# A state-space block on one core: 192 output channels split as 128 plus 64 per sequence, two decay buffers back to PSUM, both ends rearranged

## The edit

The outputs of `gcn`, `mamba_out` and `gate_pe` become one tile of 128 rows x 512 tokens, and one in which rows 0 to 63 are channels 128 to 191 of the first sequence and rows 64 to 127 the same channels of the second (256 columns). So `xg`, `xmb` and `gate` are 128 x 768 instead of 96 x 1024, weights and biases are loaded to fit, and the output bias is a product of its own. `SPARE` keeps steps 13 and 16 alone. The last three graph products of a block no longer run over into the next block. `state_sum` comes first in its step where it closes a group of eight. The output stage, its root and its variance come a step later. The first block's front and its transfers are reordered, and the last block's fuse and affine go from GpSimd to VectorE.

```diff
-SPARE = (5, 8, 13, 16)
-GCN_AT = {16: 4, 17: 1, 18: 4, 19: 2, 21: 2, 22: 3, 23: 3}
-GCN_TAIL = 19
+SPARE = (13, 16)
+GCN_AT = {16: 4, 17: 1, 18: 4, 19: 2, 21: 3, 22: 4, 23: 4}
...
-        xg = carve(KP, KT, BT)
-        xmb = carve(KP + 1, KT, BT)
+        xg = carve(P, BT + SEQ)
+        xmb = carve(P, BT + SEQ)
...
+        part = lambda m: (slice(0, BT), slice(BT, BT + SEQ))[m]
...
             spread_bc(sp, 0, 0)
-            body_sp(sp, 0, 0)
+            for f in range(DT3):
+                store(sp, 0, f)
+                if f < 2:
+                    spread(sp, 0, f)
+            for q in range(2, QS):
+                spread(sp, 0, q)
+            spread_bc(sp, 1, 1)
...
-            nc.gpsimd.tensor_tensor(xg, xg, xmb[0:KP], ALU.subtract).then_inc(diff.sem, 1)
+            nc.gpsimd.tensor_tensor(xg, xg, xmb, ALU.subtract).then_inc(diff.sem, 1)
...
-                if back and k == 19:
+                if back and k == 20:
                     root_o(gp, i - 1)
...
             yz_gp(gp, NB - 1, 1, 1)
-            diff_gp(gp, NB - 1)
-            fuse_gp(gp, NB - 1)
             root_o(gp, NB - 1)
-            for n in range(3):
-                tail_gp(gp, NB - 1, n)
...
-                last = nc.tensor.matmul(ps[0:KP, 7, :], wconv[0:rows, r, m * KP:(m + 1) * KP],
-                                        xnT[j][0:rows, k, :, tap:tap + SEQ], start=(r == 0), stop=(r == CPROD - 1))
+                flags = dict(start=(r == 0), stop=(r == CPROD - 1))
+                if m == 0:
+                    last = nc.tensor.matmul(ps[:, 7, :], wconv[0:rows, r, 0:P], xnT[j][0:rows, k, :, tap:tap + SEQ],
+                                            **flags)
+                else:
+                    for h in range(SPB):
+                        last = nc.tensor.matmul(ps[LOW * h:LOW * (h + 1), 7, 0:SEQ], wconv[0:rows, r, P:D],
+                                                xnT[j][0:rows, k, h, tap:tap + SEQ], **flags)
...
+            if m == 0:
+
+                for h, (w, x) in enumerate(ops):
+                    if h == 1:
+                        last.then_inc(gt_rows.sem, 1)
+                        pe.wait_ge(gt_rows.sem, gt_rows.at(i))
+                    nc.tensor.matmul(ps[:, 7, :], w[:, 0, 0:P], x[:, part(0)], start=(h == 0), stop=False)
+                    for n, (w, x) in enumerate(ops):
+                        last = nc.tensor.matmul(ps[:, 7, cols(h)], w[half(h), 1, 0:P], x[half(h), part(1)],
+                                                start=False, stop=(h == 1 and n == 1))
...
             for t in range(TPB):
-                for k in range(KT):
-                    last = nc.tensor.matmul(tile_in(5, t), xmb[0:KP + k, k, t * P:(t + 1) * P], wout[0:KP + k, k, :],
-                                            start=(k == 0), stop=(k == KT - 1))
+                h, at = t // 2, BT + t % 2 * P
+                rows = slice(LOW * h, LOW * (h + 1))
+                nc.tensor.matmul(tile_in(5, t), ones[:, :], b1row[:, :], start=True, stop=False)
+                nc.tensor.matmul(tile_in(5, t), xmb[:, t * P:(t + 1) * P], wout[:, 0, :], start=False, stop=False)
+                last = nc.tensor.matmul(tile_in(5, t), xmb[rows, at:at + P], wout[rows, 1, :], start=False, stop=True)
...
             for k in range(STEPS):
+                last_of_tile = k % (2 * GROUPS) == 2 * GROUPS - 1
+                if last_of_tile:
+                    state_sum(pe, i, k)
                 if k == 0:
                     z_proj(pe, i, j, 2)
                 if back:
-                    if k == 0:
-                        gcn(pe, i - 1, 1 - j, GCN_TAIL, GCN_TAIL + 1)
-                    if k == 1:
-                        gcn(pe, i - 1, 1 - j, GCN_TAIL + 1, 2 * CPROD)
...
-                state_sum(pe, i, k)
+                if not last_of_tile:
+                    state_sum(pe, i, k)
...
-            nc.scalar.activation(xg[:, m, :], ps[0:KP, 7, :], ACT.Identity, bias=xgb[:, m:m + 1])\
+            nc.scalar.activation(xg[:, part(m)], ps[:, 7, part(0) if m == 0 else slice(0, SEQ)], ACT.Identity,
+                                 bias=xgb[:, m:m + 1])\
                 .then_inc(gcn_kept.sem, 1)
...
+        def fuse_dve(dve, i):
+
+            for ev in (mo_kept, gcn_kept, gt_ready):
+                dve.wait_ge(ev.sem, ev.at(i))
+            V.tensor_tensor(xg, xg, xmb, ALU.subtract).then_inc(diff.sem, 1)
...
+        def tail_dve(dve, i):
+
+            dve.wait_ge(on_o.sem, on_o.at(i))
+            V.tensor_tensor(o, o, n2w.unsqueeze(1).broadcast_to([P, TPB, D]), ALU.mult).then_inc(tail_o.sem, 1)
...
+                if back and k == 18:
+                    out_dve(dve, i - 1, front)
                 if k not in ON_POOL:
                     product_dve(dve, i, j, k)
...
-                    if k == 17:
-                        out_dve(dve, i - 1, front)
```

More of the change, by code:

```diff
@@ L179, in build @@
         wmo = sb("wmo", [P, DT3, D])
-        wgg = sb("wgg", [KP, KT, D])
-        wgm = sb("wgm", [KP, KT, D])
-        wout = sb("wout", [KP + 1, KT, D])
+        wgg = sb("wgg", [P, KT, D])
+        wgm = sb("wgm", [P, KT, D])
+        wout = sb("wout", [P, KT, D])
         fold = sb("fold", [P, 32])
@@ L185, in build @@
         n1w, n1b = vc[:, 38:40], vc[:, 40:42]
-        gcb, cvb = vc[0:KP, 4:6], vc[0:KP, 6:8]
-        ggb, gmb = vc[0:KP, 8:10], vc[0:KP, 10:12]
+        gcb, cvb = vc[:, 4:6], vc[:, 6:8]
+        ggb, gmb = vc[:, 8:10], vc[:, 10:12]
         cw = vc[:, 12:24].rearrange("p (a b) -> p a b", b=CTAPS)
         cb, dskip = vc[:, 24:27], vc[:, 30:33]
-        xgb, gateb = vc[0:KP, 34:36], vc[0:KP, 36:38]
+        xgb, gateb = vc[:, 34:36], vc[:, 36:38]
         nega = sb("nega", [P, 2 * QS * GROUPS])
@@ L345, in build @@
         wgcn = flat(hb[0])[:, 0:2 * D].rearrange("p (k f) -> p k f", k=2)
-        gate = xnC.rearrange("p t f -> p (t f)")[0:KP, :].rearrange("p (k t) -> p k t", k=KT)
+        gate = xnC.rearrange("p t f -> p (t f)")[:, 0:BT + SEQ]
+        part = lambda m: (slice(0, BT), slice(BT, BT + SEQ))[m]
         o = xnC.rearrange("p t f -> p (t f)")[:, 0:TPB * D].rearrange("p (t f) -> p t f", t=TPB)
@@ L408, in build @@
         mo_kept = event("mamba_out_kept", KT)
+        gt_rows = event("gate_low_rows_summed")
         gt_ready = event("gate_ready", KT)
@@ L639, in _ @@
             sp.dma_start(vc[:, 38:42], d["norm1"]).then_inc(s_wc, 16)
-            for dst, name in ((wconv, "wconv"), (wxp, "wxp"), (wmo, "wmo"), (wgg, "wgg"), (wgm, "wgm")):
+            for dst, name in ((wconv, "wconv"), (wxp, "wxp"), (wmo, "wmo")):
                 sp.dma_start(dst[:, :, :], d[name]).then_inc(s_wc, 16)
-            sp.dma_start(wout[0:KP, :, :], d["wout"]).then_inc(s_wc, 16)
-            sp.dma_start(wout[KP:KP + 1, 1, :], d["outb"].rearrange("(o f) -> o f", o=1)).then_inc(s_wc, 16)
+            for dst, name in ((wgg, "wgg"), (wgm, "wgm"), (wout, "wout")):
+                sp.dma_start(dst[0:KP, 0, :], d[name][:, 0, :]).then_inc(s_wc, 16)
+                sp.dma_start(dst[KP:P, 0, :], d[name][0:P - KP, 1, :]).then_inc(s_wc, 16)
+                for h in range(2):
+                    sp.dma_start(dst[LOW * h:LOW * (h + 1), 1, :], d[name][P - KP:KP, 1, :]).then_inc(s_wc, 16)
             sp.dma_start(wdt[0:RANK, :], d["wdt"]).then_inc(s_wc, 16)
@@ L649, in _ @@
             sp.dma_start(fold[:, :], d["pick"][0:32, :].unsqueeze(1).broadcast_to([32, 4, 32])).then_inc(s_wc, 16)
-            sp.dma_start(vc[0:KP, 4:12], d["vc_fm"]).then_inc(s_wc, 16)
+            for rows, c, src in ((slice(0, KP), 4, d["vc_fm"][:, 0::2]), (slice(KP, P), 4, d["vc_fm"][0:P - KP, 1::2]),
+                                 (slice(0, LOW), 5, d["vc_fm"][P - KP:KP, 1::2]),
+                                 (slice(LOW, P), 5, d["vc_fm"][P - KP:KP, 1::2])):
+                sp.dma_start(vc[rows, c:12:2], src, allow_slow_non_contiguous=True).then_inc(s_wc, 16)
             sp.dma_start(vc[:, 12:33], d["vc_ch"]).then_inc(s_wc, 16)
@@ L664, in _ @@
             sp.sem_inc(s_alone, 1)
-            sp.wait_ge(s_wc, 16 * 44)
+            sp.wait_ge(s_wc, 16 * 55)
             sp.sem_inc(s_alone, 1)
@@ L671, in _ @@
                 sp.dma_start(dst, d[name].partition_broadcast(P)).then_inc(s_wc2, 16)
+            sp.dma_start(b1row[:, :], d["outb"].rearrange("(o f) -> o f", o=1)).then_inc(s_wc2, 16)
             spread_bc(sp, 0, 0)
-            body_sp(sp, 0, 0)
+            for f in range(DT3):
[5 more added lines that the diff above has]
+            spread_bc(sp, 1, 1)
             with sp.Fori(0, NB // 2 - 1) as ii:
@@ L846, in fuse_gp @@
             gp.wait_ge(fuse.sem, fuse.at(i, 1))
-            nc.gpsimd.tensor_tensor(xmb[0:KP], gate, xmb[0:KP], ALU.add).then_inc(fuse.sem, 1)
+            nc.gpsimd.tensor_tensor(xmb, gate, xmb, ALU.add).then_inc(fuse.sem, 1)
         def u_gp(gp, i, j, f):
@@ L1281, in mamba_out @@
             for k in range(DT3):
```

(69 more changed lines are left out.)

## The computation

```python
xn = layernorm(x)
x_gcn = xn @ gcn_w + gcn_b + conv7(xn)                 # 192 -> 192, seven taps
xm, z = split(xn @ m_in_w)                             # 384 channels each
xm = silu(causal_conv4(xm))
dt, B, C = split(xm @ m_xproj_w)
dt = softplus(dt @ m_dt_w + m_dt_b)
h[t] = exp(dt * A) * h[t-1] + dt * B * xm              # 384 channels x 16 states
y = (sum over states of h * C + D * xm) * silu(z)
x_mamba = y @ m_out_w                                  # 384 -> 192
gate = sigmoid(x_gcn @ gate_gcn_w + x_mamba @ gate_mamba_w + biases)
fused = gate * x_gcn + (1 - gate) * x_mamba
out = layernorm(fused @ out_w + out_b + x)
```

## Where the time went without the edit

| what | before |
|---|---|
| median of three runs | 3369.89 us (3367.42 to 3370.56) |
| profiled execution, its span | 3367.34 us, 3365.4 us |
| 1500 to 2300 us, inside the touched stage: PE busy | 676.99 us |
| DVE busy | 679.29 us |
| ACT busy | 538.44 us |
| POOL busy | 712.09 us |
| granted TensorE clock there | 0.91 |

### Profiler output for the unedited kernel

The page is one execution under the profiler, slowest core; times in us unless marked ns, Lnnn a source line. Parts: engine busy times, 40 slices in busy tenths (PEclk is TensorE's granted clock), DMA queues, the critical chain, the costliest instruction groups (busy, mean ns, idle before and its releaser), DMA issues. The chain is left out here.

```text
span 3365.4 us, 48904 instructions
## 1 busy us (share of the span) xinstructions
PE 2788.3 (83%) x13980; PEld 1708.6 (51%) x13981; DVE 1857.8 (55%) x2953; ACT 1560.0 (46%) x3453; POOL 1984.5 (59%) x1101
## 2 busy tenths in 40 slices
PE   3579999965988888888888888887646499999998
PEld 3457777631232332223322223232235499999998
DVE  2323332216988878888888888888647611111111
ACT  1212222225766666666676766766423233333332
POOL 5401111107889888888989889898648723323333
PEclk9859999976989989889899898998855599999999
DMA  4400000012333322333223332233023377777775
GB/s 118 111 16 15 14 14 14 5 43 93 105 108 102 101 93 77 107 105 107 86 75 105 107 107 95 76 106 108 25 99 101 109 172 163 163 160 164 163 160 118
DMA packets 169122, 320.32 MB, mean 95 GB/s; under 512 B 27716, under 2 KB 108189, under 8 KB 168774
## 3 DMA queue, kind: packets, MB, share of 16 engines
q1 hardware_dynamic: 140230, 286.95, 28.5%
q0 software_dynamic: 28800, 32.40, 5.3%
HBM read 247.28 MB, written 59.49 MB: 91 GB/s over the span
## 5 line engine op out<-in xcount | busy, mean ns | idle before, releaser
L819 POOL TENSOR_TENSOR arena<-arena 128x1024 f32<-128x1024 f32 x336 | 844.1, 2530 | 21.2 <-DMA arena<-u_scratch 18.8
L1970 DVE TENSOR_TENSOR_SCAN ps<-ps,arena 128x1024 f32<-128x1024 f32 x320 | 731.4, 2286 | 105.4 <-ACT ps L1532 78.0
L1532 ACT ACTIVATE ps<-arena,nega 128x255 f32<-128x255 f32 x1280 | 528.7, 458 | 13.1 <-DMA arena<-dt_scratch 13.1
L749 POOL DMA_INDIRECT out_dram<-arena x136 | 212.0, 1559 | 466.2 <-DMA out_dram<-arena 235.1
L1319 PE MATMUL ps<-arena,fold 128*32 128x256 f32 x3072 | 269.7, 429 | 218.8 <-DVE arena L1978 109.4
L1978 DVE TENSOR_TENSOR arena<-ps,arena 128x1024 f32<-128x1024 f32 x320 | 391.7, 1224 | 10.6
L1005 PE MATMUL ps<-arena 96*128 96x128 f32 x3264 | 388.9, 276 | 0.0
L1005 PEld LDWEIGHTS ps<-arena 96*128 96x128 f32 x3264 | 384.7, 193 | 0.0
L1261 PE MATMUL ps<-arena,wconv 128*96 128x512 f32 (+1 forms) x704 | 367.7, 651 | 2.0 <-ACT arena L1621 2.0
L1319 PEld LDWEIGHTS ps<-arena,fold 128*32 128x32 f32 x3072 | 64.4, 113 | 523.7 <-DVE arena L1978 238.9
L1467 ACT ACTIVATE arena<-ps 128x768 f32<-128x768 f32 x136 | 110.3, 811 | 454.2 <-PE ps L1005 454.2
(11 more groups left out here) (260 smaller groups left out, 4252.8 us busy)
## 6 DMA issues: line engine op xcount, KB each, us to landing
arena<-w_dram SPq DMA_DIRECT2D x136, 576.0 KB, 4.7
arena<-dt_scratch SPq DMA_DIRECT2D x96, 512.0 KB, 3.8
arena<-u_scratch SPq DMA_DIRECT2D x96, 512.0 KB, 5.1
arena<-bc_scratch SPq DMA_DIRECT2D x120, 256.0 KB, 3.7
arena<-slots_scratch SPq DMA_DIRECT2D x136, 97.0 KB, 3.4
dt_scratch<-arena SPq DMA_DIRECT2D x96, 128.0 KB
u_scratch<-arena SPq DMA_DIRECT2D x96, 128.0 KB
out_dram<-H SPq DMA_DIRECT2D x16, 384.0 KB, 2.6
```

The costliest lines, as they stand in the source:

```text
L749: gp.indirect_dma_start(out=out, out_offset=bass.IndirectOffsetOnAxis(ap=tok_s[j], axis=0), in_=ys[j], in_offset=None, compute_op=ALU.add) ...
L819: nc.gpsimd.tensor_tensor(quarters(hb[k % HRING]), quarters(ub[q % 2]), state_row(Bb[j][m], k), ALU.mult)\
L1532: last = nc.scalar.activation(quarter(buf, s)[:, 1:SEQ], quarter(dtb[q % 2], s)[:, 1:SEQ], ACT.Exp, scale=nega[:, c:c + 1])
L1970: V.tensor_tensor_scan(out=buf if k in ON_POOL else da, data0=da, data1=buf, initial=0.0, op0=ALU.mult, op1=ALU.add).then_inc(scan.sem, 1)
```

## Forecast, written ahead of the run

VectorE's scan chain was taken to pace the blocks: 3.0, 1.5 and 1.7 us make 6.2 us a block, 85% kept as 5.3 us in 16 blocks, 85 us, plus about 10 us: 3275 us, range 3230 to 3328.

## Timing with the edit

The kernel needs nearly the same time, 0.22% less.

The changed kernel takes 3361.78 us (median of 17 runs, 3350.5 to 3366.72) where the kernel before took 3369.55 us (17 runs): a ratio of 0.9978, interval 0.9971 to 0.9986. That is 8 us, not 95.

The account below looks back on a forecast made before the run.

Parts of the forecast that it names:

- The scan chain on VectorE paces the blocks: Mamba stage: no engine is full; VectorE's scan chain sets the 103.8 us block, so its idle time is what counts.
- The early state sum gives 3.0 us a block: Mamba blocks: issuing the tile-closing state sum ahead of the step's other TensorE work removes 3.0 of VectorE's 3.5 us wait.
- the wait for the decays: Mamba blocks: VectorE waits 5.9 us a block for ScalarE's decays; the prediction left this whole.
- The output stage comes a scan later, against four extra small bias products: about 1.5 us gained: Mamba output projection: one scan later (2.29 us), less four small bias products, gains about 1.5 us a block.
- Two of four scans read PSUM, 1.7 us: VectorE scans in mamba blocks: two of four read PSUM instead of SBUF, 2.29 for 3.14 us, gaining 1.7 us a block.
- The fuse operations shrink, 1.8 us: GpSimd in mamba blocks: three fuse operations go from 1024 to 768 columns, a quarter of 2.36 us each, 1.8 us.
- TensorE gains too, column groups overlap: TensorE: column groups overlap, eight matmuls in 0.64 us; no separate gain was put in the sum.
- About 10 us at the ends: Start and last block: earlier start plus last fuse and affine moved from GpSimd to VectorE give about 10 us more.
- the wait for y: Mamba blocks: VectorE waits 3.5 us a block for a state sum at y; 3.0 us of it was counted as gain.

## Looking back

### Why the prediction was wrong

The main cause of the small gain: the output stage, on the path, became 6 us a block longer, and ate what the rest of the change saves. With its bias product left out the kernel took 3275.3 us, with its 24 passes only reordered 3309.9 us, against 3361.8 us for the change and 3369.6 us before.

The prediction gave 3275 us (3230 to 3328), from 5.3 us a block in 16 blocks and 10 us at the ends. Blocks between 1500 and 2300 us, in us: "period" is from VectorE's reading of one output stage to that of the next, GpSimd's work its busy time over the blocks in the stretch (scans / 24), "rest" what is left of the period.

| kernel | period | GpSimd's work | output stage | rest |
|---|---|---|---|---|
| before | 104.1 | 92.4 | 3.6 | 8.1 |
| changed | 104.8 | 88.6 | 9.6 | 6.6 |
| changed, no bias product | 98.9 | 87.9 | 4.2 | 6.8 |
| changed, TensorE filled | 102.4 | 88.4 | 7.4 | 6.6 |
| changed, passes by rows | 102.3 | 88.6 | 6.8 | 6.9 |
| no bias product, four SBUF decays | 101.4 | 90.7 | 5.3 | 5.4 |
| no bias product, late state sum | 99.2 | 88.2 | 4.2 | 6.8 |
| before, early state sum | 105.8 | 93.4 | 5.3 | 7.1 |

- "The scan chain on VectorE paces the blocks": not borne out. In all eight kernels the period is GpSimd's work, plus the output stage, plus some 5 to 8 us; with VectorE's work in place of GpSimd's the rest runs from 6 to 13 us. The two do not add because GpSimd stands still in the stage: it is busy for 8.64 of the 8.72 us of one. But TensorE starts the stage only after GpSimd's product of step 16, VectorE stands at its result, and the root and the affine that follow on GpSimd wait for what comes of it: 46.9 us of waiting between 1500 and 2300 us, for 10.2 before the change and 14.1 without the bias product. That GpSimd sets the pace is read from this table; no run made GpSimd alone faster.
- "The early state sum gives 3.0 us a block": wrong, and the step that misled most in kind. The wait was real, 27.1 us in 800, and it vanished. But alone in the kernel before it made the time 3380.7 us for 3368.9, as the waits for the decays and for the output stage grew by 47.5 us. Taking it out of the kernel without bias product changed nothing (ratio 0.9736 for 0.9733): there the wait for the decays and two slower SBUF scans give all of it back.
- "The output stage comes a scan later, against four extra small bias products: about 1.5 us gained": wrong, and by far the largest. VectorE's wait for it rose from 30.8 to 47.2 us in the stretch. The failure is in the price of the bias products, not in the later scan: with the bias product left out VectorE waits 15.6 us in eight blocks for a stage of 4.2 us, where it waited 30.8 us in seven for one of 3.6 us (what the later scan is worth in time was not tried alone). From 3.6 to 9.6 us, the 6.0 us are by the rows: four products more at 0.36 us, 1.4 us; twelve changes between 1, 128 and 64 rows at 0.52 - 0.36 = 0.16 us, 1.9 us; and the rest, 2.7 us, is the time at half clock (9.6 - 12 x 0.52 = 3.4 us, and 3.6 - 2.88 = 0.7 us before). These shares are an estimate from pair spacings; the runs show their sum, and that the order alone is worth 2.8 us of the stage. The prediction had taken a product of one row for a small one; between products of other row counts it takes the same 0.52 us as one of 128. Before, the bias was the 97th row of a product that was there anyway.
- The Trainium skill, TensorEngine Tiling (Array Packing), Tiling Modes, says that changing the tiling mode drains TensorE. The trace is in line with it: a change of rows at each product gives 0.52 us, two alike in a row 0.42 us each at full clock.
- "Two of four scans read PSUM, 1.7 us": too much. The mean of 3.14 us hid four different steps: the two scans that moved had taken 3.42 and 2.40 us and take 2.28 us now, 1.3 us less together, and of the two left in SBUF one stayed at 4.0 us and the other grew from 2.76 to 3.77 us, so VectorE won 0.3 us a block. The buffers still gain, on the engine that the prediction had put down as room: GpSimd's products became 2.1 us a block shorter, and with four SBUF decays back the kernel without bias product took 3312.4 for 3275.3 us, in part through a longer output stage (5.3 for 4.2 us).
- The Trainium skill, GPSIMD Engine Reference, Specifications, says that GpSimd shares its SBUF interfaces with VectorE and contends with VectorE instructions of two SBUF inputs. The trace agrees: in the kernels before and after the change a scan with two SBUF inputs takes 2.4 to 4.0 us, with one in PSUM 2.28 us, and GpSimd's mean product falls with fewer of them.
- "The fuse operations shrink, 1.8 us": right, three times 2.36 to 1.81 us, 1.6 us. With the 2.1 us of the products it makes up nearly all of the 3.8 us by which GpSimd's work fell.
- "TensorE gains too, column groups overlap": no run tried this part alone. TensorE's busy time between 1500 and 2300 us rose from 677.0 to 704.1 us, and its granted clock fell from 0.91 to 0.82. Filling the idle places raised it to 0.88 and gave 34 us; yet the reordered passes gave 52 us at an unchanged 0.82. So the lower clock is a part of the cause, through the output stage, and not the main one.
- "About 10 us at the ends": right, 8.8 us at the start and 1.5 us at the end.

That the sum for the kernel without the bias product, 3275 us, is what was predicted for the change is luck: its blocks are 5.2 us shorter than before, as the prediction wanted, but GpSimd's work fell by 4.5 us in them (92.4 to 87.9), and the wait for y, 3.0 us of the sum, was worth nothing.

### What to carry to other kernels

A wait that is removed can come back as another wait, as the wait for y did here; before pricing it, add up the work of each engine per block and ask which sum the period follows, as here GpSimd's work plus one stage whose delay comes back to GpSimd. In a stage on the path, count matmul products by number and by changes of their row count, not by their rows: here a bias of one row cost a whole product, and the reordering alone was worth 52 us. A mean over unlike steps is no price for the steps that a change touches. Work moved to match a layout (a bias row that had been folded into a product) belongs in the sum at the price of the stage where it lands.

### What the runs showed of the hardware

- A product of 1 row, of 64 rows and of 128 rows, each with 192 columns, takes the same 0.52 us at full clock when the row count goes 1, 128, 64 from product to product. Two alike of 1 or 128 rows take some 0.43 us each, and products of 96 and 97 rows in turn take 0.36 us.
- The granted clock in the output stage of the changed kernel fell to half 3.1 us into the stage (1.00, then 0.51), with a 1.4 us wait of TensorE ahead of it, and in the kernel without one-row products it stayed full through the 4.2 us of the stage, with a 1.0 us wait ahead. Whether the one-row products bring the fall was not tried; with four SBUF decays and no such products it fell in some blocks too.
- Without the bias product, VectorE's two SBUF scans take 2.50 us in the mean with the wait for y and 3.81 us without it. The rows of step 13 show what the difference turns on. In the changed kernel the scan starts 1.84 us before a GpSimd product ends, takes 3.99 us, and ends 2.15 us after that product; a scan that starts as the product ends takes 2.28 us, here in the kernel without bias product and with the late state sum:

```profile
1639.77 2.35 POOL L833 TENSOR_TENSOR arena<-arena,g_wv 128x1024 f32<-128x1024 f32 x1
1640.28 3.99 DVE L2033 TENSOR_TENSOR_SCAN arena<-arena 128x1024 f32<-128x1024 f32 x1
```

```profile
1597.73 2.37 POOL L833 TENSOR_TENSOR arena<-arena,g_wv 128x1024 f32<-128x1024 f32 x1
1600.07 2.28 DVE L2032 TENSOR_TENSOR_SCAN arena<-arena 128x1024 f32<-128x1024 f32 x1
```

  By these rows such a scan is not slowed evenly but stands until the product that was running is done. It goes the other way too: in the changed kernel two GpSimd products that have the scan of step 16 beside them take 6.67 us together, where two without it take 4.67 us.
